# First pass of a graph kernel: all 1,491 tiles gathered by GpSimd instead of 1,477 by GpSimd and 14 row by row through the SP queue

### What does this kernel compute?

```python
gathered = node_feats[node_idx]                      # node_idx = src, 200,000 rows
scores = jnp.einsum('ed,d->e', gathered, W[0])
seg_max = jax.ops.segment_max(scores, he_idx, num_segments=num_hyperedges)   # he_idx = dst
w = jnp.exp(scores - seg_max[he_idx])
denom = jax.ops.segment_sum(w, he_idx, num_segments=num_hyperedges)
w_norm = w / jnp.maximum(denom, 1e-20)[he_idx]
out = jax.ops.segment_sum(w_norm[:, None] * gathered, he_idx, num_segments=num_hyperedges)
...
x = _layernorm(x + out)      # then a GAT, a GCN and a message MLP layer
```

### What was edited?

The list `FETCHED0`, the functions that fetch and await its rows, and their buffers, semaphores and offsets are gone. GpSimd issues one indirect DMA for each of the 1,491 tiles, and ScalarE and VectorE read every tile from the ring.

```diff
--- before.py
+++ after.py
@@ -47,7 +47,6 @@
 APART = 6
 FETCHED = ([], [NB * b + NB - 1 for b in range(6, 96, APART)])
 DEEP = 3
-FETCHED0 = [NB * b + NB - 1 for b in range(9, 90, APART)]
 W0, W1, XR = F + 1, H * DH + H + 1, F + 8
 GX = 18
 assert B <= P and ELAST % P == 64
@@ -124,11 +123,9 @@
                         return
                     for i, n in enumerate((16, 16, 16, 16, 8)):
                         consts["landed"][i] += 16 * n
-                    edge_soft(nc, sb, 1, t0_d, acc, hist, dict(consts, rows=rows, src=a["src"]), d)
+                    edge_soft(nc, sb, 1, t0_d, acc, hist, dict(consts, rows=rows), d)
                     for i, n in enumerate((32, 32, 20, 20, 19)):
                         consts["landed"][i + 3] += 16 * n
-                    for k in range(len(FETCHED0)):
-                        consts["far"][k % DEEP] += 16 * P
                 if debug:
                     dump(nc, acc[:, :, :].rearrange("p a r -> p (a r)"), dram("acc0_d", (P, RANKS), F32))
                 if stop <= 1:
@@ -842,7 +839,6 @@
 
         rows = s("rows", [P, NR, 4, width]) if gat else c["rows"]
         early = 0 if gat else GX
-        lane = {} if gat else {t: k for k, t in enumerate(FETCHED0)}
         S = s("S", [P, NS, 4, P])
         zb = s("zb", [P, 512], BF16)
         pen = s("pen", [P, 2, P + 1])
@@ -890,10 +886,6 @@
         else:
             ho, lo = s("ho", [P, 2, 4, NT], BF16), s("lo1", [P, 2, 4, P], BF16)
             xw = s("xw", [P, 4 * (GX - GB), F])
-            frow = s("frow", [P, DEEP, W0])
-            flist = s("flist", [1, len(FETCHED0) * P], I32)
-            byte = table.rearrange("n f -> (n f)").bitcast(U8).rearrange("(o x) -> o x", o=1)
-            s_far, s_list = c["s_far"], sem("s_list")
             s_zero = sem("s_zero")
             HEAD, NUMBER = 44, GR - sum(last_sizes)
             cnt, ne, cum, local, pos, away, node, ntri = (s(n, [NT, P]) for n in
@@ -915,31 +907,11 @@
         def landed(b):
             if NBAT - b < len(last_sizes):
                 return signal(b), c["landed"][b - NBAT] + 16 * fetched[b]
-            own = [fetched[k] if gat else max(0, fetched[k] - max(0, 4 * GX - 4 * first[k])) - len(apart(k)) for k in range(b % 2, b + 1, 2)]
+            own = [fetched[k] if gat else max(0, fetched[k] - max(0, 4 * GX - 4 * first[k])) for k in range(b % 2, b + 1, 2)]
             return signal(b), 16 * sum(own)
 
         def own_tiles(g):
             return 1 if gat else 0
-
-        def apart(b):
-            return [t for t in lane if batch[t // 4] == b]
-
-        def far_row(e, t):
-
-            k = lane[t]
-            e.wait_ge(s_far[k % DEEP], 16 * P * (k // DEEP + 1))
-            return frow[:, k % DEEP, :]
-
-        def fetch(e, t):
-
-            k = lane[t]
-            if k >= DEEP:
-                e.wait_ge(s_sca, FETCHED0[k - DEEP] // 4 + 1)
-            for p in range(0, P, 16):
-                r0 = load_values(nc, SP, flist[0:1, k * P + p:k * P + p + 16], N * W0 * 4)
-                for i in range(16):
-                    e.dma_start(frow[p + i:p + i + 1, k % DEEP, :].bitcast(U8), byte[:, bass.ds(r0[i], W0 * 4)]
-                                ).then_inc(s_far[k % DEEP], 16)
 
         def stages(i):
             b = 0 if i < 0 else batch[i] + 1 if i < GR else NBAT
@@ -954,10 +926,6 @@
 
         @block.sync
         def _(e):
-            if not gat:
-                e.dma_start(flist[:, :].rearrange("o (k e) -> o k e", e=P),
-                            c["src"][0:E // P * P].rearrange("(o t e) -> o t e", o=1, e=P)[:, FETCHED0[0]:FETCHED0[-1] + 1:NB * APART, :]
-                            ).then_inc(s_list, 16)
             for b in range(NBAT):
                 n, have, t0 = count[b], fetched[b], 4 * first[b]
                 if gat:
@@ -984,10 +952,6 @@
                         e.dma_start(row_pen(b)[:, k, h, 1 - k:1 - k + n],
                                     d["rowpen"][k].rearrange("(o b) t -> o (b t)", o=1)[:, t0:t0 + n]
                                     ).then_inc(s_pen[b % 2], 16)
-                if b + 1 < NBAT:
-                    for t in apart(b + 1):
-                        e.wait_ge(s_init, 2)
-                        fetch(e, t)
                 if gat and b == 1:
                     e.dma_start(dn[:, :, :], d["xp"][0:NP, F + 6:F + 8].rearrange("(t p) k -> p t k", p=P)).then_inc(s_dn, 16)
             if hist is not None:
@@ -1001,8 +965,6 @@
                 if g >= NR:
                     e.wait_ge(s_mm, g - NR + 1)
                 for j in range(SIZE[g]):
-                    if 4 * g + j in lane:
-                        continue
                     b16, t = divmod(4 * g + j, NB)
                     e.indirect_dma_start(rows[:, g % NR, j, :], None, table,
                                          bass.IndirectOffsetOnAxis(ap=idx[:, b16, t:t + 1].bitcast(I32), axis=0)
@@ -1043,8 +1005,7 @@
                     t = 4 * (g - first[b]) + j
                     for h in range(heads):
                         v = rows[:, g % NR, j, h * DH:(h + 1) * DH] if gat else rows[:, g % NR, j, 0:F]
-                        x = far_row(e, 4 * g + j)[:, 0:F] if 4 * g + j in lane else v
-                        last = e.activation(v, x, ACT.Copy, scale=wc[:, b % 2, t * heads + h:t * heads + h + 1])
+                        last = e.activation(v, v, ACT.Copy, scale=wc[:, b % 2, t * heads + h:t * heads + h + 1])
                 last.then_inc(s_sca, 1)
 
             ready, scaled = 0, 0
@@ -1263,9 +1224,6 @@
                         last = e.tensor_copy(sv[:, 0:min(ng, NR - u)], sw)
                         if u + ng > NR:
                             last = e.tensor_copy(sv[:, NR - u:ng], rows[:, 0:u + ng - NR, :, wid:wid + heads])
-                        for t in apart(b):
-                            e.drain()
-                            last = e.tensor_copy(sc[:, t - 4 * first[b], :], far_row(e, t)[:, wid:wid + heads])
                         last.then_inc(s_chain, 1)
                     else:
                         at0 = 4 * first[b]
@@ -1465,10 +1423,6 @@
             if gat:
                 spread(0)
             for i in range(-AHEAD if gat else -STEPS, GR + 1):
-                if i == 0 and not gat:
-                    e.wait_ge(s_list, 16)
-                    e.tensor_scalar(flist[:, :], flist[:, :], float(W0 * 4), None, ALU.mult)
-                    e.drain().then_inc(s_init, 1)
                 todo = stages(i)
                 if i >= 1:
                     g = i - 1
```

### What does the profiler show before the change?

How to read it: one execution, slowest core, us unless ns; L and a number is a source line. 1 busy time by engine, 2 the same in 40 slices (tenths; PEclk the granted TensorE clock), 3 DMA queues, 4 the chain that set the end, 5 groups by cost and what they waited for, 6 DMA issues and landing times. The chain is left out here.

```text
span 8533.1 us, 117807 instructions
## 1 busy us (share of the span) xinstructions
PE 4882.4 (57%) x26943; PEld 4016.7 (47%) x27385; DVE 5213.4 (61%) x11737; ACT 2344.7 (27%) x7991; POOL 6175.6 (72%) x6684
## 2 busy tenths in 40 slices
PE   3554445467466666666854444444466666666666
PEld 2443334346355555555543333333355555555553
DVE  7765556567688888888632222222256777777776
ACT  2222222235365565566610000000031111111115
POOL 7777777775777777777257777777767777777775
PEclk8766666668788888888965555555577777777878
DMA  6222222224555555555322222222224444444441
GB/s 133 55 54 54 54 55 54 54 54 140 124 124 125 126 125 125 125 125 125 77 66 53 53 53 53 53 53 53 53 83 127 121 120 119 120 121 120 120 119 40
DMA packets 869664, 769.76 MB, mean 90 GB/s; under 512 B 385029, under 2 KB 727930, under 8 KB 868607
## 3 DMA queue, kind: packets, MB, share of 16 engines
q0 software_dynamic: 230416, 528.66, 25.0%
q1 hardware_dynamic: 626235, 228.48, 11.5%
q10 hardware_dynamic: 12344, 5.06, 0.3%
HBM read 707.24 MB, written 54.30 MB: 89 GB/s over the span
## 5 line engine op out<-in xcount | busy, mean ns | idle before, releaser
L581 POOL DMA_INDIRECT rows_sum<-t_d,idx x1563 | 1478.4, 946 | 680.9 <-issue 476.3
L1007 POOL DMA_INDIRECT rows_h<-t_d,idx x1563 | 1487.1, 951 | 482.4 <-issue 466.6
L581 POOL DMA_INDIRECT rows_mlp<-t_d,idx x1548 | 1468.0, 948 | 472.9 <-issue 471.6
L1007 POOL DMA_INDIRECT rows<-t_d,idx x1477 | 1403.3, 950 | 450.6 <-issue 444.8
L640 PE MATMUL pn_sum<-S_sum,rows_sum 128*128 128x128 f32 x3126 | 805.0, 439 | 1003.1 <-DMA rows_sum<-t_d,idx 993.6
L640 PEld LDWEIGHTS pn_sum<-S_sum,rows_sum 128*128 128x128 f32 x3126 | 692.9, 326 | 1240.3 <-issue 1239.8
L772 DVE TENSOR_TENSOR big<-big,pn_sum 128x512 f32 x391 | 269.3, 689 | 1434.1 <-PE pn_sum L640 1433.5
L1047 ACT ACTIVATE rows_h<-rows_h,wc_h 128x64 f32<-128x64 f32 x4688 | 1134.6, 337 | 9.8
L1152 PE MATMUL pn_h<-S_h,rows_h 128*128 128x128 f32 x6252 | 989.4, 315 | 116.8 <-DVE S_h L1375 100.9
L1152 PEld LDWEIGHTS pn_h<-S_h,rows_h 128*128 128x128 f32 x6252 | 929.1, 226 | 245.9 <-issue 213.6
L620 PE MATMUL pre_mlp<-dw_mlp,ST_mlp 128*128 128x128 f32 x3126 | 578.8, 343 | 724.1 <-DVE ST_mlp L59 708.1
(11 more groups left out here) (361 smaller groups left out, 7705.1 us busy)
## 6 DMA issues: line engine op xcount, KB each, us to landing
dw_mlp<-bd_d SPq DMA_DIRECT2D x1563, 64.0 KB
frow_mlp<-t_d ACTq DMA_DIRECT2D x1920, 0.5 KB
frow_h<-t_d SPq DMA_DIRECT2D x1792, 0.5 KB
lrb_h<-lrrow_d SPq DMA_DIRECT2D x196, 128.0 KB
lrb_mlp<-lrrow_d SPq DMA_DIRECT2D x98, 256.0 KB
rows_h<-t_d,idx POOLq DMA_INDIRECT x1563
dw_h<-xp_d SPq DMA_DIRECT2D x1563, 3.0 KB
rows_sum<-t_d,idx POOLq DMA_INDIRECT x1563
```

Source lines behind the costliest of these rows:

```text
L581: e.indirect_dma_start(rows[:, g % NR, j, :], None, table, bass.IndirectOffsetOnAxis(ap=idx[:, b, t:t + 1].bitcast(I32), axis=0)).then_inc ...
L1007: e.indirect_dma_start(rows[:, g % NR, j, :], None, table, bass.IndirectOffsetOnAxis(ap=idx[:, b16, t:t + 1].bitcast(I32), axis=0)).then_i ...
```

### What were the times without the change?

| what | value |
|---|---|
| median of 3 runs | 8519.0 us (8518.41 to 8521.34) |
| the profiled execution's own time | 8534.89 us |
| its span | 8533.1 us |
| busy in the span: PE, DVE, ACT, POOL | 57%, 61%, 27%, 72% |
| first pass: first and last start of its GpSimd gathers (L1007) | 105.4 and 1958.0 us |

### What did the forecast say?

The prediction took GpSimd's gather queue to bound the first pass: 14 added gathers x 1.255 us = 17.6 us, all reaching the kernel's end, so 8519.0 + 17.6 = 8536.6 us, rounded to 8536.5, range 8531 to 8541.

### What happened to the run time?

About level: a run takes 0.18% more time than it did.

| | before | changed | changed over before |
|---|---|---|---|
| median of 27 runs | 8520.57 us (8515.31 to 8525.45) | 8536.26 us (8530.45 to 8540.15) | +15.7 us, 1.0018 (95% interval 1.0012 to 1.0023) |
| profiled execution, its span | 8533.1 us | 8554.3 us | |
| first pass: first and last start of GpSimd's gathers | 105.39 and 1957.99 us | 106.05 and 1971.68 us | last one 13.7 us later |
| VectorE's wait for the last gather, node stage after it | 3.27 us, 132.0 us | 3.01 us, 135.3 us | |

The kernel became slower by 0.18%, a whisker less than the 0.2% bound. (The node stage is taken from the first scatter of its results by GpSimd to the first gather of the second pass.)

The account below looks back on a forecast made before the run.

Parts of the forecast that it names:

- The main cause: First pass: GpSimd's gathers bound it, one starting every 1.25 us; the change adds 14 gathers to this queue.
- All of the delay at the queue's end: End of the first pass: all 17.6 us passed on to the kernel's end; later passes unchanged, shifting as a whole.
- The fetches don't slow the gathers: First pass: with SP busy fetching, a gather still took 0.95 us and started 1.25 us after the one before.
- The forecast's way to a smaller change: First pass: if single-row traffic stretched gathers elsewhere, its removal gives 7 us back and the kernel takes about 8529 us.
- 14 times 1.255 us = 17.6 us: First pass: 14 added gathers at the mean step, 1852.6 us for 1,476 steps, add 17.6 us.
- The "7 us" of lengthened gathers: First pass: gathers ran 1852.6 us where steps of 1.25 us would make 1845, so some were stretched, about 7 us.
- Beside the path: First pass: removing 1,792 single-row fetches, 14 small score copies and the offsets' multiplication was taken not to touch the path.
- The side of the bound: Whole kernel: 0.2% slower is 8536.0 us; chances 0.57 for slower, 0.40 for within 0.2%, 0.03 for faster.
- The likelier case given: Whole kernel: slower by over 0.2%, that is above 8536.0 us, chance 0.57.

### Why was the prediction right in its direction and size, and where steps of it missed?

The measured outcome: 8520.6 us became 8536.3 us, +15.7 us (ratio 1.0018, 1.0012 to 1.0023); on a second chip +14.6 us. Forecast was 8536.5 us, +17.5 us on the 8519.0 us then known for the kernel before.

- **The main cause was forecast, and is shown.** The first pass runs at the pace of GpSimd's queue of indirect DMAs, one step per tile of about 1.25 us, and the change put 14 more tiles on it. In a run in which nobody brought 53 tiles instead of 14, 39 fewer on the queue, the kernel took 8473.9 us against 8522.2: 1.24 us for each gather.
- **All of the delay at the queue's end reaches the kernel's end.** The forecast read this from VectorE's 3.27 us wait for the last gather and GpSimd's 57 us wait in the node stage. The changed trace has 3.01 and 57.94 us, and the last gather comes 13.7 us later (14.6 us in a second pair of profiles), beside 15.7 and 14.6 us in the medians.
- **"The fetches don't slow the gathers": right.** With the row fetches kept while GpSimd gathered all tiles the kernel took 8543.4 us against 8526.4 us of the kernel before on that chip, +17.0 us, and 2.8 us were lost in steps longer than the usual one of the queue. That is 0.5 us in one gather at the multiplication of the offsets, which that kernel still has, and 2.3 us otherwise, beside the 2.0 and 1.9 us of the changed kernel. The forecast's way to a smaller change, in which the end of the traffic gives 7 us back and the kernel takes 8529 us, didn't come about.
- **The term that was mis-sized is 14 times 1.255 us = 17.6 us.** The 1.255 us is a mean that holds both the usual step (1.251 us) and the steps lengthened by VectorE, 6.2 us over the pass; it was taken to be the same after the change. It wasn't: the losses beyond the usual step fell to 2.0 us (in the second pair from 4.4 to 1.9 us). So 17.5 us for the gathers, less 2.5 to 4.2 us, is what the pass took. The "7 us" of lengthened gathers that the forecast named as its strongest risk were real (6.2 us) and a part of them did come back, but not by the end of the row fetches, the cause that the forecast named.
- **"Beside the path" missed for two of the three things that the change removes.** The forecast counted the row fetches, the 14 small score copies on VectorE and the multiplication of the list of 1,792 row offsets as free. The fetches were. The multiplication wasn't: in all four profiles of kernels that have it one gather meets it and takes 1.42 to 1.75 us; in the four without it no gather took more than 1.13 us. It costs the path 0.5 to 0.8 us, once. The copies weren't either: each starts the softmax chain of its batch 0.23 us later, and scans of the chain then fall closer ahead of gathers. In the 14 batches that have such a copy the long gathers (0.97 us or more, where 0.95 us is usual) cost 4.0 us beyond the usual, in 6 comparable batches without it 0.7 us (2.4 and 0.5 us in a second profile). An estimate from these numbers: 14 batches without the copy would have lost 14/6 x 0.7 = 1.6 us, so the copies cost 2.4 us of the path (1.2 us in the second profile), and with the multiplication's 0.65 us (0.8 us) that is 3.1 of the 4.2 us (2.0 of the 2.5 us) by which the losses fell.
- **The side of the bound missed narrowly.** The likelier case given, slower by over 0.2%, asked for +17.0 us; 0.18% was measured. The interval spans the bound, and the 2.5 to 4.2 us above decide it. That the median itself was hit within 0.3 us owes something to the kernel before, whose median over 27 runs is 1.6 us above the first three.

What sets the losses is seen in the spacing of the traces: a gather is long when it starts within some 0.25 us after a VectorE instruction that reads two tensors from SBUF and is still running (39 of 40 at 0.05 to 0.20 us, against 1 of 225 where one tensor lies in PSUM). Replacing the softmax scans of 0.42 to 0.48 us by instructions of 0.28 us with the same operands brought the longest gather of the steady part from 1.14 to 1.05 us. Why the changed kernel's gathers meet fewer of them is shown by the batches of one trace and by runs that took more than one thing away: in the first pair of traces, with the separate score copy, two scans of a batch mostly start 0.07 to 0.17 us ahead of a gather and cost it up to 0.19 us; without it one of them starts 0.17 to 0.26 us ahead and costs 0.03 to 0.12 us. A run without the 14 tiles, which kept the batches of 63 gathers but had neither the fetches nor the separate copies nor the multiplication, lost 3.0 us; one that kept the fetches and the multiplication but not the copies lost 2.8 us. No run took the copies alone away, so their 1.2 to 2.4 us stay an estimate, and the rest of the difference, 0.5 to 1.1 us, has no cause shown.

### What carries over to other kernels?

Where one queue bounds a pass, price a moved item by the queue's step, here 1.25 us of GpSimd per indirect DMA, and check that the wait at the end of the pass is for that queue. Use the usual step for the items and keep the lost time as a term of its own, since it depends on what runs beside the queue and changes with it. An instruction on an engine with slack isn't free for that reason alone: look at what it moves, here a chain whose scans then meet the queue's items at a worse moment. A shift of 0.2% is read from the start of the last item in a trace, not from one pair of spans, whose other stages here moved by 4 us with the granted clock.

### What did the hardware show that I had not expected?

- An indirect DMA on GpSimd is held up by VectorE instructions that read two tensors from SBUF: 0.18 us for a scan of 0.48 us that began 0.11 us ahead of it, 0.05 us for one that began 0.24 us ahead, nothing measurable from 224 of the 225 instructions with one tensor in PSUM that ran at such a moment. A scan that began less than 0.10 us ahead could be held instead: 13 such scans took 0.51 to 0.55 us instead of 0.48 us, and their gathers the usual time.
- An int32 multiplication of 1,792 elements on a single partition (1.07 us) held a gather that had started 0.41 us before it, and the gather took 1.60 us instead of 0.95.
- 1,792 single-row DMAs on SP's queue lengthened no gather: of the 574 gathers that started while SP was fetching, none took more than 0.96 us.
